# Unit 0's row maxima over three PSUM banks, with the pieces around them in another order, in an attention and mixture-of-experts kernel

## The chip, the cores and the metric

One Trainium2 chip, all 8 cores, one program without any exchange between them. Each core computes 256 of the 2048 tokens. The metric is device time in microseconds of the slowest core.

## The reference

One pre-norm layer over x of 2048 tokens by 128 in float32: `x = x + attention(layernorm(x))`, then `x = x + ffn(layernorm(x))`.

```python
q, k, v = x @ Wq.T + bq, x @ Wk.T + bk, x @ Wv.T + bv        # 16 heads of 8
scores = einsum('bihd,bjhd->bhij', q, k) / scale
logits = li[:, :, None, :] + lj[:, None, :, :] + rel_b       # 3 relation classes
bias = einsum('bijk,hk->bhij', softmax(logits), logical_bias)
weights = softmax(scores + sigmoid(x @ gate_W.T + gate_b) * bias)
out = einsum('bhij,bjhd->bihd', weights, v) @ Wo.T + bo
# ffn: router x@Wr1+br1 -> layernorm -> gelu -> @Wr2+br2 -> softmax, top 2 of 8 experts, renormalized
# expert: x1, x2 = split(x @ W1[e] + b1[e]); y = (x1 * gelu(x2)) @ W2[e] + b2[e]; sum of weight * y
```

## The kernel before, in words

Every engine's program is written out by hand, and semaphores join them: what an engine does next is the order of its own calls in the source, and a step moves only where that text or one of a few tables moves it (`MAXIMA_AT`, `ROUTE_AT`, `LAST_AT`, `CAP_AT`, `WARM`). Each engine runs its list strictly in order, so a wait holds all that is behind it.

*Prologue.* Four chunks of 512 tokens (`FC` = 4) are normalized, transposed (`xT`), turned into keys (`kh`, `kl` for high and low halves, stacked by DMA into `kst`), values (`V`) and relation logits. PE makes three rows of logits per chunk, `logits(c, r)` (L1294, 128x512 in fp32, into banks 0 to 3 in turn); ScalarE takes eight exponentials of them per chunk (`relation_exps(c, t)`, L688, semaphore `ex`), VectorE and GpSimd sum them (`sums`, L948 and L552) and cap them (`cap`, L956), and ScalarE turns sums into probabilities by a logarithm, an exponential and a cast (`probabilities`, L694, L700, L705). Their halves go to DRAM and come back as the bias "stack" (`pst`), through SP's queue. `values(c)` is four matmuls on PE (L1302) and a copy to `V` on ScalarE (L714); two banks, 7 and 4, are used in turn.

*Maxima of unit 0.* A unit is 64 own tokens with 16 heads; there are 4. Softmax needs a bound of every row of scores: 32 products per unit (`MAXS`, L1310) of 128x512, of each of which VectorE takes the maximum (L961 for unit 0, L968 later). A product may overwrite its bank only when the maximum is taken (`mxused`). VectorE's `shift(0)` (L978), PE's `shift_transpose(0)` (L1342) and `shift_rows(0)` on both engines bring the result into the operand `qb`. `keep_busy` (L1332) issues products into a bank that nobody reads; their counts stand in `WARM`.

*Steps.* A step is 128 keys of one unit, 16 to a unit, 64 in all. PE adds the bias from the stack (L1356) and the products (L1399) in one of two score banks, ScalarE takes the exponential (L782), PE multiplies by V two steps later (L1444). The maxima of units 1 to 3 are spread over the steps by `maxima_jobs`. At fixed steps of the next unit the finished unit's output goes from PE (`outputs`, L1454) to VectorE (`normalize`: a reciprocal, two multiplications L1000, a bias addition L1006), PE (`out_transpose`, L1459), ScalarE (`copy_transposed`, L795) and PE (`out_project`, L1466). Step 12 is the first to need the last quarter of the first stack (`st_late`).

*Router and experts.* For the first 128 tokens the router runs beside the steps of units 2 and 3 at the steps of `ROUTE_AT`; its weights are transposed and b2 added between loop and experts. GpSimd meanwhile splits W1 into halves (L631, L633, L635). The tail, 64 hidden blocks for 8 experts and two token tiles (L1513, L833, L1156, L1527), follows, with the second tile's router at the places of `LAST_AT`.

Of the kernel before, what the change touches and what calls it, by code (L numbers as in the profile page):

```python
# [18 lines left out]
ALU = mybir.AluOpType  # L19
# [3 lines left out]
P = 128  # L23
# [25 lines left out]
IB = 8  # L49
# [23 lines left out]
LATER = [("wvT", D), ("woT", GH * D), ("bv", VP * HD), ("bo", D), ("diag", IB), ("wr1", R1), ("br1", R1), ("lns", R1), ("lnb", R1),  # L73
# [124 lines left out]
def layer(nc, sb, sem, g):  # L198
# [4 lines left out]
    with ExitStack() as ctx:  # L203
# [75 lines left out]
                 "exps", "av", "osb", "o_ps", "den", "att", "attb", "aT_ps", "aT", "y_ps", "bo", "y", "st",  # L279
# [24 lines left out]
        TRANSPOSED = VALUES = (7, 4)  # L304
# [3 lines left out]
        BUSY_BANKS = (7, 3)  # L308
# [45 lines left out]
        with nc.Block() as block:  # L354
# [295 lines left out]
            def _(act):  # L650
# [61 lines left out]
                def values(c):  # L712
                    act.wait_ge(s["v_ps"], c + 1)
                    nc.scalar.copy(V[:, CT * c:CT * (c + 1), :, 0:VW - 1],  # L714
                                   banks[VALUES[c % 2]].rearrange("p (t g n) -> p t g n", t=CT, g=H // VH)).then_inc(s["v"], 1)
# [29 lines left out]
                values(0)  # L745
                values(1)
                for t in range(QT):
                    relation_exps(2, t)
                values(2)
# [23 lines left out]
                relation_exps(3, 0)  # L773
                probabilities(0, 1, QUARTERS[0])
                values(3)
# [95 lines left out]
            def _(dve):  # L871
# [86 lines left out]
                def maxima(lo, hi):  # L958
                    for m in range(lo, min(hi, MAXS)):
                        dve.wait_ge(s["mxs"], m + 1)  # L960
                        nc.vector.reduce_max(mx[:, m:m + 1], psM[:, m % 2, :], AX_X).then_inc(s["mxused"], 1)  # L961
# [834 lines left out]
```

## Time and profile before

| | us |
|---|---|
| median of 3 runs (lowest, highest) | 237.14 (236.96, 240.11) |
| the profiled execution | 235.53 |
| its span on the slowest core (core 2) | 233.7 |
| spans of the 8 cores | 225.3 to 233.7 |
| busy on core 2: PE, VectorE, ScalarE, GpSimd | 195.7, 159.1, 150.1, 100.3 |

The page in 40 slices of 5.84 us, each digit the busy share in tenths; PEclk is the granted clock of TensorE:

```profile
PE   0189695878799899389889899999997969999995
...
PEclk9999997695555799959999999999999999999999
```

Slices 6 to 13 (35 to 82 us) are the later prologue and the first steps, slice 17 is step 12, and from slice 32 on it is the experts. The rows of timelines give for each group of instructions the start and the time from first start to last end, and in brackets how long the engine sat idle before and what ended that.

### The profile page before, as it was taken

The numbers are of one execution on the slowest core, as the hardware profiler recorded it, in microseconds if no ns is written. First come the engines' busy times: TensorE is split into PE (matmuls) and PEld (weight loads), VectorE is DVE, ScalarE is ACT, GpSimd is POOL, SyncE is SP. The second block draws the span as 40 slices with busy tenths as digits, with TensorE's granted clock in tenths as the row PEclk, the third lists the DMA queues.
The fourth block names the chain that finished last, engine by engine and source line by source line (L and its number), as shares of the span: only waits on it lengthen the run. The fifth ranks groups of instructions, "written<-read, shape, count | busy, mean of one in ns | idle before, by whom it ended". The sixth has DMA issues, their size and how long they took to land.

```text
span 233.7 us, 7976 instructions; the slowest of 8 cores (225.3 to 233.7 us)
## 1 busy us (share of the span) xinstructions
PE 195.7 (84%) x3372; PEld 133.1 (57%) x3372; DVE 159.1 (68%) x391; ACT 150.1 (64%) x257; POOL 100.3 (43%) x110
## 2 busy tenths in 40 slices
PE   0189695878799899389889899999997969999995
PEld 0155221433134566157557666776665659999994
DVE  0965477674663889357879888995377487778663
ACT  2336999474482789618957676677885855555562
POOL 8920456634199228566144003339197473120000
PEclk9999997695555799959999999999999999999999
DMA  7600919047103402374466566254454830000000
GB/s 186 171 1 0 134 31 127 1 100 189 27 17 95 117 23 48 88 172 127 97 153 146 122 174 139 83 169 119 168 150 123 190 101 4 4 0 14 1 3 11
DMA packets 17427, 21.19 MB, mean 91 GB/s; under 512 B 3504, under 2 KB 11184, under 8 KB 16944
## 3 DMA queue, kind: packets, MB, share of 16 engines
q1 hardware_dynamic: 17248, 20.22, 36.3%
q8 instruction: 26, 0.43, 0.9%
q10 hardware_dynamic: 144, 0.47, 0.8%
q14 instruction: 9, 0.07, 0.1%
HBM read 14.72 MB, written 4.39 MB: 82 GB/s over the span
## 4 chain that ended last, share of the span: by engine, by line
PE 57%; DVE 19%; ACT 10%; DMA 6%; issue 6%; POOL 1%; DVEq 0%; ACTq 0%; SPq 0%; POOLq 0%
PE psO L1444 9%; PE psM L1527 6%; PE psS L1356 6%; PE psM L1310 6%; PE psS L1513 5%; PE psS L1399 5%; DVE mx L968 5%; PE psS L1294 5%; ACT xn L782 3%; DVE mx L961 3%; DMA xs<-x 2%; DMA pst<-p_parts 2%; DMA p_parts<-pp 2%; PE psM L1263 2%; PE psX L1302 2%
## 5 line engine op out<-in xcount | busy, mean ns | idle before, releaser
L782 ACT ACTIVATE xn<-psS 128x1024 f32<-128x1024 f32 x64 | 65.1, 1023 | 26.6 <-PE psS L1356 26.1
L968 DVE TENSOR_REDUCE mx<-psM 128x1 f32<-128x512 f32 x92 | 59.0, 686 | 15.0 <-PE psM L1310 14.1
L1310 PE MATMUL psM<-kst,qb 64*128 64x512 f16 x124 | 47.2, 429 | 10.9 <-DVE mx L961 8.2
L1444 PE MATMUL psO<-xn,V 128*17 128x128 f32 x1024 | 42.5, 284 | 0.7 <-issue 0.6
L1399 PE MATMUL psS<-qb,kst 64*128 64x128 f16 x512 | 37.2, 224 | 0.9 <-issue 0.6
L1356 PE MATMUL psS<-acur,pst 48*128 48x64 f16 x768 | 32.2, 196 | 6.2 <-issue 4.7
L1356 PEld LDWEIGHTS psS<-acur,pst 48*128 48x128 f16 x768 | 22.0, 97 | 18.3 <-issue 14.5
L961 DVE TENSOR_REDUCE mx<-psM 128x1 f32<-128x512 f32 x32 | 20.8, 686 | 12.7 <-PE psM L1310 12.2
L1444 PEld LDWEIGHTS psO<-xn,V 128*17 128x17 f32 x1024 | 23.1, 99 | 9.8 <-issue 3.9
L1310 PEld LDWEIGHTS psM<-kst,qb 64*128 64x128 f16 x124 | 11.0, 97 | 26.8 <-DVE mx L961 15.4
L1399 PEld LDWEIGHTS psS<-qb,kst 64*128 64x128 f16 x512 | 25.2, 98 | 1.4 <-issue 0.7
L833 ACT ACTIVATE G<-psS,b1s 128x128 f32<-128x128 f32 x43 | 15.5, 367 | 10.4 <-DVE hid L1156 5.1
L552 POOL TENSOR_TENSOR prob<-prob,ex 128x1024 f32<-128x1024 f32 x6 | 14.5, 2422 | 17.0 <-ACT ex L688 17.0
L562 POOL TENSOR_TENSOR pp<-prob,pp 128x512 f16<-128x512 f32 (+1 forms) x7 | 16.8, 2404 | 11.7 <-ACT pp L705 11.4
L1527 PE MATMUL psM<-pst,hid 128*128 128x128 f32 x128 | 21.1, 289 | 0.6 <-DVE xs L1169 0.3
L1513 PE MATMUL psS<-xp,prob 128*128 128x128 f16 x258 | 19.9, 219 | 0.0
L1156 DVE SCALAR_TENSOR_TENSOR hid<-psS,b1s,G 128x128 f32<-128x128 f32 x43 | 14.6, 348 | 6.5 <-ACT G L833 5.7
L1527 PEld LDWEIGHTS psM<-pst,hid 128*128 128x128 f32 x128 | 16.7, 191 | 1.4 <-issue 1.0
L1294 PE MATMUL psS<-xT,dJb 128*128 128x512 f32 x24 | 16.1, 770 | 1.6 <-DVE qud L938 1.6
L1513 PEld LDWEIGHTS psS<-xp,prob 128*128 128x128 f16 x258 | 16.7, 98 | 0.6 <-issue 0.2
L631 POOL TENSOR_SCALAR xT<-xT 128x1024 f32<-128x1024 f32 x4 | 4.2, 1044 | 21.6 <-DMA xT<-w 21.6
L688 ACT ACTIVATE ex<-psS,turn 128x512 f32<-128x512 f32 x16 | 10.3, 707 | 3.5 <-PE psS L1294 3.5
(213 smaller groups left out, 314.1 us busy)
## 6 DMA issues: line engine op xcount, KB each, us to landing
p_parts<-pp SPq DMA_DIRECT2D x7, 512.0 KB, 4.2
pst<-p_parts SPq DMA_DIRECT2D x10, 256.0 KB, 3.8
xs<-w SPq DMA_DIRECT2D x8, 256.0 KB, 4.3
xT<-w SPq DMA_DIRECT2D x8, 256.0 KB, 4.0
pst<-w SPq DMA_DIRECT2D x4, 512.0 KB, 4.3
pst<-p_parts SPq DMA_DIRECT2D x14, 128.0 KB, 2.9
kst<-pst SPq DMA_DIRECT2D x12, 128.0 KB, 4.5
xs<-x SPq DMA_DIRECT2D x4, 256.0 KB, 5.8
```

The costliest lines, as they stand in the source:

```text
L562: nc.gpsimd.tensor_tensor(a[:, first:end, 1, cols], prob[:, t, c, first:end, cols], a[:, first:end, 0, cols], ALU.subtract).then_inc(s["lo ...
L782: nc.scalar.activation(ET[:, k % 2, :], psS[:, k % 2, :], ACT.Exp).then_inc(s["exps"], 1)
L833: nc.scalar.activation(G[:, n % PACE, :], banks[X2_BANKS[n % PACE]][:, 0:P], ACT.Gelu_apprx_tanh, bias=b1s[:, e, FT + ft:FT + ft + 1], sca ...
L961: nc.vector.reduce_max(mx[:, m:m + 1], psM[:, m % 2, :], AX_X).then_inc(s["mxused"], 1)
L968: nc.vector.reduce_max(mx[:, job.m:job.m + 1], max_banks[job.bank], AX_X).then_inc(s["mxused"], 1)
L1294: nc.tensor.matmul(banks[row % 4], dJb[:, r, :], xT[:, cols(c)], start=True, stop=True).then_inc(s["b_ps"], 1)
L1310: nc.tensor.matmul(out, qb[side, n, gr].rearrange("p z i -> p (z i)"), kst[side, gr, cols(c)], start=True, stop=True).then_inc(s["mxs"], 1)
L1356: return nc.tensor.matmul(score_bank(k, v).rearrange("p (h i) -> p h i", h=HPS)[:, :, at:at + IB], stacks[t, c][side, b, jj * P:(jj + 1) * P],
L1399: ins = nc.tensor.matmul(score_bank(k, v)[:, gr * P:(gr + 1) * P], kst[side, gr, j * P:(j + 1) * P], qb[side, n, gr].rearrange("p z i -> p ...
L1444: ins = nc.tensor.matmul(psO[32 * r:32 * r + VW, a * P:(a + 1) * P], V[:, j, at, :], ET[:, k % 2, at * P:(at + 1) * P], start=j == 0 and a ...
L1513: ins = nc.tensor.matmul(banks[bank][:, 0:P], w1p[:, e, wpart, here], xp[:, xpart, t, :], start=k == 0, stop=k == 2)
L1527: ins = nc.tensor.matmul(banks[SUM_BANK][:, 0:P], hid[:, to % 2, ft, :], w2s[:, e, ft, :], start=ft == 0, stop=ft == FT - 1)
```

## The change

- Unit 0's maxima use three banks (`max_banks`: the two of `psM` and `psX`), so values have only bank 4 (`VALUE_BANK`) and each `values(c)` on PE waits for the copy of the one before.
- The calls on PE between the first maxima and the loop stand in another order, as do ScalarE's. VectorE takes maxima 2 and 3 ahead of the second relation sum, has the last cap behind the shift rows, and copies the last chunk's values (`last_values`), which ScalarE did.
- The dummy products among the last maxima go to bank 0: four ahead of `values(3)` and two behind each of the last three, where there were one each behind three of them.
- `normalize` of a unit in the loop is spread over three steps; `out_transpose` is at the unit's step 6 instead of 4, `out_project` at 8 instead of 6. The value bias is added by ScalarE in `copy_transposed`, two operations with a bias by partition in place of one copy and VectorE's addition.
- Most of the router's steps for the first tile are three steps earlier (its statistics two later); weights and b2 stand inside the loop, at steps 62 and 63.

```diff
-        TRANSPOSED = VALUES = (7, 4)
+        TRANSPOSED = (7, 4)
+        VALUE_BANK = 4
-        BUSY_BANKS = (7, 3)
+        BUSY_BANKS = (0, 3)
...
                 def copy_transposed(n):
...
-                    nc.scalar.copy(attT[:, :, w * UQ:(w + 1) * UQ],
-                                   psX[0:VP * HD, 2 * P:3 * P].rearrange("p (z i) -> p z i", z=GH)).then_inc(s["aT"], 1)
+                    for z in range(GH):
+                        nc.scalar.activation(attT[:, z, w * UQ:(w + 1) * UQ],
+                                             psX[0:VP * HD, 2 * P + z * UQ:2 * P + (z + 1) * UQ], ACT.Identity,
+                                             bias=C("bv")[0:VP * HD, z:z + 1]).then_inc(s["aT"], 1)
...
+                def last_values():
+                    dve.wait_ge(s["v_ps"], FC)
+                    nc.vector.tensor_copy(V[:, CT * (FC - 1):, :, 0:VW - 1], banks[VALUE_BANK]...)
...
                 low_keys(3)
+                maxima(2, 4)
                 sums(1)
-                maxima(2, CAP_AT[0])
+                maxima(4, CAP_AT)
                 cap(2)
-                maxima(CAP_AT[0], CAP_AT[1])
-                cap(3)
-                maxima(CAP_AT[1], MAXS)
+                maxima(CAP_AT, MAXS)
                 shift(0)
+                last_values()
                 shift_rows(0)
+                cap(3)
...
                     if n > 0 and j == OUTPUTS_AT:
-                        normalize(n - 1)
+                        output_sums(n - 1)
+                    if n > 0 and OUTPUTS_AT < j <= OUTPUTS_AT + GH:
+                        divide(n - 1, j - OUTPUTS_AT - 1)
...
-                        if m >= 2:
-                            pe.wait_ge(s["mxused"], m - 1)
-                        max_product(0, m, psM[:, m % 2, :])
+                        if m == THIRD:
+                            pe.wait_ge(s["kl"], 3)
+                        if m >= len(max_banks):
+                            pe.wait_ge(s["mxused"], m - len(max_banks) + 1)
+                        max_product(0, m, max_banks[m % len(max_banks)])
...
-OUTPUTS_AT, OUT_TRANSPOSE_AT, PROJECT_AT = 2, 4, 6
+OUTPUTS_AT, OUT_TRANSPOSE_AT, PROJECT_AT = 2, 6, 8
...
-CAP_AT = (24, 29)
-WARM = (1, 3, 4, 0)
+CAP_AT = 25
+WARM = (2, 3, 4, 4)
```

ScalarE's calls after `probabilities(0, 0)` were values(0), values(1), relation_exps(2, 0), (2, 1), values(2), top_columns(0), relation_exps(3, 0), a quarter of probabilities, values(3), relation_exps(3, 1). They are now values(0), relation_exps(2, 0), values(1), relation_exps(2, 1), top_columns(0), relation_exps(3, 0), values(2), the quarter, relation_exps(3, 1).

PE, second half of unit 0's maxima, before (`dJb` marks logits, `wvT` in `cst` with `xT` values, `kst,qb` a maximum's product, `kst` alone a dummy):

```order
L1310 MATMUL psM<-kst,qb 128x512 x3
L1294 MATMUL psS<-xT,dJb 128x512
L1310 MATMUL psM<-kst,qb 128x512 x3
L1294 MATMUL psS<-xT,dJb 128x512
L1310 MATMUL psM<-kst,qb 128x512 x3
L1302 MATMUL psO<-cst,xT 128x128 x4
L1310 MATMUL psM<-kst,qb 128x512
L1332 MATMUL psX<-kst 128x512
```

and in the changed kernel:

```order
L1310 MATMUL psS<-xT,dJb 128x512
L1326 MATMUL psM<-kst,qb 128x512
L1326 MATMUL psX<-kst,qb 128x512
L1326 MATMUL psM<-kst,qb 128x512 x2
L1318 MATMUL psO<-cst,xT 128x128 x4
L1326 MATMUL psX<-kst,qb 128x512
L1326 MATMUL psM<-kst,qb 128x512 x2
L1350 MATMUL psS<-kst 128x512 x4
L1318 MATMUL psO<-cst,xT 128x128 x4
L1326 MATMUL psX<-kst,qb 128x512
L1350 MATMUL psS<-kst 128x512 x2
```

Every third product goes to `psX`, four dummies stand ahead of the last values, and two behind each of the last products.

VectorE in unit 3, before (`den` and `att` are unit 2's output, L1006 its bias, `hr` the router's hidden layer):

```order
L996 RECIPROCAL den<-psX 128x8
L1000 TENSOR_TENSOR att<-psX,den 64x64 x2
L1006 TENSOR_TENSOR att<-att,cst 128x64
L1034 TENSOR_TENSOR xp<-xT,xp 128x128
L1039 TENSOR_TENSOR hr<-psM,cst 128x64
```

and in the changed kernel:

```order
L1051 TENSOR_TENSOR hr<-psM,cst 128x64
L1053 BN_STATS stats<-hr 128x6
L1056 BN_AGGR mv<-stats 128x2
L122 TENSOR_SCALAR var<-mv 128x1
L1004 RECIPROCAL den<-psX 128x8
L173 TENSOR_SCALAR newton<-rstd,var 128x1
L175 TENSOR_SCALAR newton<-newton 128x1
L177 TENSOR_SCALAR rstd<-rstd,newton 128x1
L1071 TENSOR_SCALAR hr<-hr,mv,rstd 128x64
L1073 TENSOR_TENSOR hr<-hr,cst 128x64
L1075 TENSOR_TENSOR hr<-hr,cst 128x64
L1081 TENSOR_TENSOR hu<-hr 128x64
```

The two divisions of unit 2 now stand behind the router's normalization (two rows further, after L1083 and L1085), and the bias is gone.

## Rows read from the trace of the kernel before

**Rows 1.** The spans of the cores, with the mean granted clock of each.

```profile
core 1: 229.7 us, clock 0.948
core 2: 233.7 us, clock 0.912
```

**Rows 2.** Core 2, timeline of PE: start us, us, instructions, [idle <-releaser].

```profile
33.52 1.13 PE L1294 MATMUL psS<-xT,dJb 128*128 128x512 f32 x2
37.70 0.42 PE L1310 MATMUL psM<-kst,qb 64*128 64x512 f16 x1 [3.06 <-DVE mx L961]
...
46.55 0.39 PE L1310 MATMUL psM<-kst,qb 64*128 64x512 f16 x1 [0.78 <-DVE mx L961]
...
56.14 2.08 PE L1294 MATMUL psS<-xT,dJb 128*128 128x512 f32 x2
...
72.34 1.91 PE L1332 MATMUL psS<-kst 128*128 128x512 f16 x4
```

**Rows 3.** Windows, core 0, then 2: busy us by engine, PEclk, DMA share, GB/s.

```profile
42.00:62.00 20.00, 15.79 (x63) 7.13 (x62) 14.77 (x24) 12.67 (x24) 10.87 (x6) 0.94 0.38 92
...
52.00:74.00 22.00, 19.40 (x48) 7.49 (x47) 13.09 (x21) 11.75 (x24) 13.56 (x9) 0.50 0.33 84
...
38.80:44.50 5.70, 5.70 (x16) 2.99 (x16) 2.50 (x5) 4.64 (x6) 3.06 (x3) 0.50 0.46 36
```

**Rows 4.** Timeline of VectorE in the prologue, core 2 twice, then core 1.

```profile
36.96 2.67 DVE L961 TENSOR_REDUCE mx<-psM 128x1 f32<-128x512 f32 x4
...
54.85 2.08 DVE L961 TENSOR_REDUCE mx<-psM 128x1 f32<-128x512 f32 x3 [1.85 <-PE psM L1310]
...
37.94 1.70 DVE L948 TENSOR_TENSOR prob<-prob,ex 128x1024 f32<-128x1024 f32 x1 [1.49 <-ACT ex L688]
```

**Rows 5.** Core 1: prologue window, a V copy; the page's row of logits' exponentials.

```profile
40.30:68.00 27.70, 20.36 (x75) 8.49 (x76) 20.55 (x35) 20.86 (x34) 17.97 (x10) 0.90 0.43 81
...
50.05 0.59 ACT L714 COPY V<-psO 128x512 f32<-128x512 f32 x1 [3.37 <-PE psO L1302]
...
L688 ACT ACTIVATE ex<-psS,turn 128x512 f32<-128x512 f32 x16 | 10.3, 707 | 3.5 <-PE psS L1294 3.5
```

**Rows 6.** ScalarE's exponentials of steps 0 and 12: core 1 twice, core 2 twice.

```profile
73.07 1.02 ACT L782 ACTIVATE xn<-psS 128x1024 f32<-128x1024 f32 x1 [2.08 <-PE psS L1356]
...
98.27 1.02 ACT L782 ACTIVATE xn<-psS 128x1024 f32<-128x1024 f32 x1 [3.69 <-PE psS L1356]
...
75.70 1.02 ACT L782 ACTIVATE xn<-psS 128x1024 f32<-128x1024 f32 x1 [2.04 <-PE psS L1356]
...
102.95 1.02 ACT L782 ACTIVATE xn<-psS 128x1024 f32<-128x1024 f32 x1 [5.76 <-PE psS L1356]
```

**Rows 7.** Core 2: PE at step 12, and the first stack's last reads.

```profile
99.95 0.37 PE L1356 MATMUL psS<-acur,pst 48*128 48x64 f16 x6 [4.70 <-issue]
...
54.51 1.35 SPq L393 DMA_DIRECT2D pst<-p_parts  x2
```

**Rows 8.** Core 2: bias additions (ns min/median/max), ScalarE behind unit 0.

```profile
L1006 DVE TENSOR_TENSOR att<-att,cst x4: 226/470/902, 115.4 to 190.6; 128x64 f32<-128x64 f32 x4
...
118.91 0.26 ACT L795 COPY attT<-psX 64x128 f32<-64x128 f32 x1 [1.66 <-PE psX L1459]
```

**Rows 9.** Core 4, end of the loop: PE before the weights, and a window.

```profile
181.65 0.38 PE L1490 MATMUL psM<-cst,wts 128*8 128x128 f32 x1 [3.18 <-DVE wts L1136]
...
180.00:186.00 6.00, 4.35 (x31) 3.74 (x32) 4.32 (x12) 1.93 (x6) 1.57 (x1) 0.51 0.32 88
```

**Rows 10.** Core 2, router in unit 3: VectorE, GpSimd, ScalarE; and step 63.

```profile
171.45 1.99 DVE L1059 TENSOR_SCALAR hr<-hr,mv,rstd 128x64 f32<-128x64 f32 x1
...
171.25 2.13 POOL L635 TENSOR_TENSOR prob<-xs,prob 128x1024 f16<-128x1024 f32 x1
...
178.31 0.26 ACT L811 ACTIVATE hu<-hu 128x64 f32<-128x64 f32 x1 [1.89 <-DVE hu L1073]
...
185.31 1.02 ACT L782 ACTIVATE xn<-psS 128x1024 f32<-128x1024 f32 x1 [0.27 <-PE psS L1356]
```

More of the change, by code:

```diff
@@ L714, in values @@
                     nc.scalar.copy(V[:, CT * c:CT * (c + 1), :, 0:VW - 1],
-                                   banks[VALUES[c % 2]].rearrange("p (t g n) -> p t g n", t=CT, g=H // VH)).then_inc(s["v"], 1)
+                                   banks[VALUE_BANK].rearrange("p (t g n) -> p t g n", t=CT, g=H // VH)).then_inc(s["v"], 1)
                 root(0)
@@ L745, in _ @@
                 values(0)
+                relation_exps(2, 0)
                 values(1)
-                for t in range(QT):
-                    relation_exps(2, t)
-                values(2)
+                relation_exps(2, 1)
                 def top_columns(n):
@@ L773, in _ @@
                 relation_exps(3, 0)
+                values(2)
                 probabilities(0, 1, QUARTERS[0])
-                values(3)
                 relation_exps(3, 1)
@@ L1222, in _ @@
                         weigh(0)
-                copy_weights(0)
+                    if k == ROUTE_AT["copy_weights"]:
+                        copy_weights(0)
                 add_b2(0)
@@ L1296, in values @@
                 def values(c):
-                    if c >= 2:
-                        pe.wait_ge(s["v"], c - 1)
+                    if c > 0:
+                        pe.wait_ge(s["v"], c)
                     else:
-                        pe.wait_ge(s["kl"], c + 3)
+                        pe.wait_ge(s["kl"], FC)
                     for t in range(CT):
-                        ins = nc.tensor.matmul(banks[VALUES[c % 2]][:, t * P:(t + 1) * P],
+                        ins = nc.tensor.matmul(banks[VALUE_BANK][:, t * P:(t + 1) * P],
                                                xT[:, (CT * c + t) * P:(CT * c + t + 1) * P], C("wvT"), start=True, stop=True)
@@ L1549, in _ @@
                 logits(1, 1)
+                maxima(2, 3)
                 logits(1, 2)
-                maxima(2, 4)
+                maxima(3, 5)
                 logits(2, 0)
-                maxima(4, 6)
+                maxima(5, 7)
                 logits(2, 1)
-                maxima(6, 8)
+                maxima(7, 8)
                 pe.wait_ge(s["later"], 16)
@@ L1560, in _ @@
                 maxima(10, 13)
-                values(1)
-                maxima(13, 16)
                 logits(3, 0)
                 pe.wait_ge(s["k_in1"], K_INS)
-                maxima(16, 19)
-                values(2)
-                maxima(19, 22)
-                logits(3, 1)
-                maxima(22, 25)
-                logits(3, 2)
-                maxima(25, 28)
+                maxima(13, 17)
+                values(1)
+                maxima(17, 20)
+                logits(3, 1)
+                maxima(20, 22)
+                logits(3, 2)
+                maxima(22, 26)
+                values(2)
+                maxima(26, 29)
+                pe.wait_ge(s["ex"], EXPS * (FC - 1))
+                keep_busy(BUSY_BANKS[0], WARM[3])
                 values(3)
-                pe.wait_ge(s["v"], FC - 1)
-                keep_busy(BUSY_BANKS[0], WARM[3])
-                for m in range(28, MAXS):
+                for m in range(29, MAXS):
                     maxima(m, m + 1)
-                    if m < MAXS - 1:
-                        keep_busy(BUSY_BANKS[0], WARM[0])
-                pe.wait_ge(s["v"], FC)
+                    keep_busy(BUSY_BANKS[0], WARM[0])
                 pe.wait_ge(s["v_ones"], 1)
@@ L1675, in maxima_jobs @@
 def maxima_jobs():
-    at, done, used = [[] for _ in range(STEPS)], MAXS, [MAXS - 1, MAXS, 0]
+    at, done, used = [[] for _ in range(STEPS)], MAXS, [MAXS, MAXS, MAXS]
     for n in range(1, UNITS):
```

57 lines of the change are left out of this document (30 added, 27 removed).

## The prediction, made before the changed kernel had run

> **What bounds the kernel now.** I read the spans of the cores first. The time is that of the slowest of eight; core 2 is it with 233.7 us and a mean granted clock of 0.912, core 1 has 229.7 and 0.948 [rows 1]. The spread starts before the first step of the loop (step 0; its first exponential of scores is ACT line L782): on core 1 that is at 73.07 us, on core 2 at 75.70 [rows 6].
>
> Next the timeline of PE on core 2 [rows 2]. Unit 0's maxima use two banks. PE makes two products, an interleaved fp32 group (L1294 or L1302) and a third product, which must wait until VectorE has read the first: 0.78 us each time. Before that comes one long wait, 3.06 us, while VectorE does the relation sums ahead of maxima that could already be read. The group costs about 1.1 us at full clock and 2.0 at half (1.13 and 2.08). The windows [rows 3] show what follows: on core 0 the stretch 42 to 62 has a granted clock of 0.94, on core 2 the stretch 52 to 74 has 0.50, the 1.2 GHz level. There VectorE idles 1.85 us before each run of three reductions [rows 4], though one reduction takes 0.6 us (four in 2.67 with overlap). So the prologue is bound by a two-bank exchange between PE and VectorE, with ScalarE behind it (it idled 3.37 us before one V copy [rows 5]).
>
> Behind it are four smaller places: a wait of PE for the late quarter of the stack at step 12, 4.70 us on core 2 [rows 7]; the outputs of unit 0, where VectorE's bias addition took up to 0.90 us and ScalarE waited 1.66 us for the transpose of what it fed [rows 8]; the end of the loop, where PE waited 3.18 us on core 4 for the router's weights and ran at 0.51 of the clock around it [rows 9]; and the router's normalization [rows 10].
>
> **The prologue, worked on core 1**, which starts its second relation sum latest (37.94 us [rows 4]). From 40.3 to 68.0 VectorE is busy 20.55 us and ScalarE 20.86 us [rows 5], so both could finish well before 68.
> VectorE: two maxima (2 and 3) go ahead of the sum, where it stood idle (−1.2), and the last cap goes behind the shift rows (−0.6): 18.75 us. The third bank holds a reduction's input during each 1.1 us group, so most waits go. Left over by order: logits(3,1) needs the exponentials of row 7, after ScalarE's values(0), four exponentials, values(1) and one more. These are seven operations of 0.59 to 0.71 us, which overlap by about 0.1 [rows 5], some 4 us behind the casts, while VectorE has reductions to do for only 2: about 1.9 us idle; the dummy products among the last maxima add about 1.3 (four ahead of values(3), two behind each, 0.22 us apiece, an estimate: half of the 0.48 that four at half clock took each [rows 2], rounded down). So the shift ends at 40.3 + 18.75 + 3.2 = 62.2; a step-by-step walk through the waits gives 61.3, and I take 61.3 to 62.2.
> ScalarE: one V copy goes to VectorE (−0.5 net of overlap), 0.5 stays as a wait: 40.3 + 20.9 = 61.2. Both chains meet.
> From there to step 0's exponential core 1 needed 5.1 us after its last exponential of logits (which ended shortly before 68.0), part of it at half clock. At full clock I count dummy products 0.7, transposes 0.5, shift rows 0.7, products and the other side's biases 1.3: 3.2. Between 3.2 and 5.1 I take 3.5. The V copy (0.6) lies under dummies and transposes, the cap (0.6) behind the shift rows under PE's products.
> Step 0 on core 1: about **64.8 us instead of 73.07, 8.3 earlier**. Core 2 comes out of that sum 3.3 us sooner (36.96 [rows 4] against 40.3), so 61.5 instead of 75.70: the late core becomes core 1. The stack for step 0 is no obstacle: its last reads are issued by 55.9 on core 2 [rows 7] and need 2 to 3 us.
>
> **Steps 0 to 12.** The late quarter hangs on ScalarE's pieces at steps 0 to 5, then GpSimd, a write and two reads; none of it moves against step 0. Core 1 takes 25.2 us, core 2 27.25 (102.95 − 75.70) [rows 6]. I keep 25.2, core 1's own: step 12 at 90.0. The wait stays.
>
> **From step 12 to the end** core 1 takes 229.7 − 98.27 = 131.4 us.
> Outputs: the bias addition leaves VectorE (0.23 to 0.90 [rows 8]) and divisions fall between maxima, so unit 0's hand-over no longer starves PE: −1.4. ScalarE gets two 64-column operations for one copy, three times in the loop: +0.25 each, +0.7. Still one wait per unit for the transpose.
> Router: PE no longer waits for weights ahead of unit 3's outputs. Gain 1.0 us on core 2, 3.18 plus some 2 of half clock on core 4 [rows 9]; core 1 at the low end, −1.5. The two small matmuls, the copy and the b2 addition leave the tail for the loop, −0.5 in one, +0.3 in the other.
> Sum 131.4 − 2.4 = **129.0**.
> Core 1's span: 64.8 + 25.2 + 129.0 = 219.0. The profiled execution took 235.53 for a span of 233.7, so 1.8 lies around it: 220.8. The median of the runs shown, 237.14, is 1.6 above that execution: **222 us**.
>
> **A rule against the change.** The router's chain of VectorE moves ahead of the two divisions of unit 2, and out_transpose at step 54 waits for these. One of its 64-column operations took 1.99 us, beside a 2.13 us GpSimd operation [rows 10]; the bias addition, as wide, took between 0.23 and 0.90 [rows 8]. With six such operations and three narrower ones the chain can thus last some 2 us (at 0.23) or 6.9 (171.45 to 178.31). It starts at about step 51 and PE reaches the transpose 3 steps later; steps 12 to 63 took 82.4 us on core 2 (102.95 to 185.31 [rows 6, 10]), 1.6 each, so after 4.8 us: a stall of nothing to 2 us. Against it stands the 1.89 us that ScalarE waited for the same chain before [rows 10]. I take zero net. The Trainium skill, SBUF — State Buffer, section "SBUF: two separate sides", has an exclusive lock: a VectorE operation with two SBUF inputs blocks while GpSimd reads. By it the weights' split on GpSimd would hold this chain wherever they meet, and the stall would be the 2 us.
>
> **Rivals.**
> *A, the forecast, 0.50*: 217 to 226.
> *B, one fall of the clock on a late core, 0.20*: three banks still leave waits (1.3 us at logits(3,1), the wait for the last exponentials), and core 2 stayed at 0.50 with PE busy 19.40 of 22 us. Against it: 38.8 to 44.5 on core 2, PE busy 5.70 of 5.70, ended back at full clock (the product at 46.55 takes 0.39 us) [rows 2, 3], and with three banks PE at half clock never stops. Price: half the 10 us in question, 5 us, 227. The Trainium skill, TensorE: Matmul & The Clock Gate, section on psum-queue depth-cycling, reports a matmul kernel whose clock oscillates because cycling through PSUM banks idles PE briefly and often; this is that case.
> *C, the stack, 0.12*: all cores now write at once, and core 1's 25.2 becomes core 2's 27.25 or one worse; with a fall of the clock at the wait, +4: 226.
> *D, the router's chain stalls PE, 0.11*: +2 and a spell of half clock, 225.
> *E, slower, 0.04*: the whole prologue from 40 us runs at 1.2 GHz. PE's work there is 8 groups of 2.0 us, about 20 product slots of 0.54, 15 dummies of 0.5 and 2.0 of transposes: 36 us, so step 0 on core 1 comes at 79, 6 later than now; with core 2's 27.25 and 131.4 the span is 237.7, the time 241. It decides where the granted clock of 40 to 62 is under 0.55. The dummies alone are 7.5 us of it.
> *F, no gain, 0.03*: step 0 comes early, but the stack for step 8 or 12 is bound to DMA and not to step 0, and gives it back: 236.
>
> **Numbers.** 222. The range 216 to 229 holds A, nearly all of B, C and D (low end: the 3.2 us instead of 3.5 behind the shift, and the router's full 5 us on the last core). About 2% (4.7 us) is what a measurement of this kernel tells from no change. Faster by more: A, C, D and nearly all of B, 0.91; within: F and the tails, 0.06; slower: the worse half of E and the unforeseen, 0.03.
>
> **What would show it.** Right: step 0 at 61 to 65 us on all cores, less than 4 us apart; no wait of over 2 us of PE between 34 and 58; VectorE's shift at 58 to 62; granted clock over 0.9 from 35 to 60; still a 3 to 5 us wait at step 12; no wait of ScalarE of over 1.5 us for unit 0's transpose; no wait for the weights at the loop's end. Wrong: a window of 0.5 in the prologue (B, E), the first biases of step 0 waiting for a DMA (C), PE idle at step 54 (D).

## The result, and the profile after

The changed kernel takes 229.89 us (median of 4 runs, 228.77 to 232.8), the kernel before, on the same chip, 237.05. The ratio is 0.9682, with a 95% interval of 0.9584 to 0.978: faster by 3.2%. The forecast was 222 us with a range of 216 to 229, so the time lies 0.9 us above the range, and about half of the gain is missing. Some executions of either kernel come out some per cent slower, with a lower clock on one die; the medians are over all runs, the ratios leave those out.

The cores' spans in the profiled execution (228.77 us), with the mean granted clock:

```profile
core 1: 225.4 us, clock 0.962
core 2: 226.3 us, clock 0.940
...
core 4: 227.0 us, clock 0.947
```

Against rows 1 the span of core 1 is 4.3 us shorter, that of core 2 7.4. To see where, I cut each core's span by the start of the first exponential of scores (ACT L782) of a step, and average over the eight cores. "Sum" is the start of VectorE's second relation sum, "shift" the start of its L986 (L978 before).

| us, mean of 8 cores (lowest to highest) | before | after |
|---|---|---|
| sum | 36.2 | 36.3 |
| from sum to shift | 31.6 (28.6 to 36.5) | 27.0 (26.5 to 29.4) |
| step 0 starts at | 73.1 (69.8 to 78.8) | 66.4 (64.7 to 68.4) |
| steps 0 to 12 | 24.8 (22.5 to 27.2) | 27.4 (24.8 to 29.5) |
| steps 12 to 32 | 35.0 | 33.2 |
| steps 32 to 48 | 25.4 | 26.1 |
| steps 48 to 63 | 21.5 (20.1 to 24.1) | 24.1 (22.3 to 26.0) |
| step 63 to the end | 50.2 | 47.1 |
| span | 230.0 | 224.4 |

So 6.7 us came from the prologue, 1.8 from steps 12 to 32 and 3.1 from the tail. 2.6 went back in steps 0 to 12, 0.7 and 2.6 in steps 32 to 63.

**The prologue.** The timeline of core 1 (start, us, engine, line; in brackets the idle time before and what ended it):

```profile
51.80 2.77 DVE L958 TENSOR_SCALAR prob<-prob 128x1024 f32<-128x1024 f32 x1
...
61.88 0.44 DVE L986 TENSOR_REDUCE shpad<-mx 64x8 f32<-64x32 f32 x2
...
63.79 2.15 DVE L958 TENSOR_SCALAR prob<-prob 128x1024 f32<-128x1024 f32 x1
...
55.23 0.39 PE L1326 MATMUL psM<-kst,qb 64*128 64x512 f16 x1 [2.69 <-DVE mx L963]
...
57.10 1.92 PE L1318 MATMUL psO<-cst,xT 128*128 128x128 f32 x8
...
67.31 0.39 PE L1326 MATMUL psM<-kst,qb 64*128 64x512 f16 x1 [2.02 <-DVE mx L976]
...
51.69 2.34 POOL L553 TENSOR_TENSOR prob<-prob,ex 128x1024 f32<-128x1024 f32 x1
...
63.05 2.35 POOL L553 TENSOR_TENSOR prob<-prob,ex 128x1024 f32<-128x1024 f32 x1
...
54.61 1.15 ACT L695 ACTIVATE prob<-prob 128x512 f32<-128x512 f32 x2 [1.77 <-DVE prob L958]
...
64.89 1.02 ACT L782 ACTIVATE xn<-psS 128x1024 f32<-128x1024 f32 x1 [0.75 <-PE psS L1374]
```

L958 is cap, a minimum with a constant, from SBUF to SBUF. Here cap(2) takes 2.77 us and cap(3) 2.15. Each starts while a GpSimd addition (L553) runs, and ends about half a microsecond behind it (54.57 against 54.03, 65.94 against 65.40). All eight cores have cap(2) at 2.75 to 2.78 us; cap(3) takes 2.15 to 2.23 on six of them, and 0.73 and 0.99 on cores 2 and 6, where steps 0 to 8 take 13.4 and 13.7 us instead of 16.2 to 17.0. In the kernel before, core 1 had both caps at 0.7 us, the second right behind such an addition, not in it:

```profile
59.25 0.68 DVE L956 TENSOR_SCALAR prob<-prob 128x1024 f32<-128x1024 f32 x1
...
64.01 0.69 DVE L956 TENSOR_SCALAR prob<-prob 128x1024 f32<-128x1024 f32 x1 [0.15 <-POOL prob L552]
...
61.61 2.36 POOL L552 TENSOR_TENSOR prob<-prob,ex 128x1024 f32<-128x1024 f32 x1 [4.22 <-ACT ex L688]
```

On four cores, 2, 3, 4 and 6, the second cap already took 1.66 us before the change, beside a GpSimd subtraction. Core 2:

```profile
67.26 1.66 DVE L956 TENSOR_SCALAR prob<-prob 128x1024 f32<-128x1024 f32 x1
```

Behind cap(2) PE waits 2.69 us for a maximum, and then computes the last values in 1.92 us, where the group at full clock takes 1.16. Behind cap(3) PE waits 2.02 us in step 0. That the caps cost something was in the prediction, at 0.6 us each; that they can last four times as long was not.

**Step 12** still waits for the late quarter of the stack, as rows 7 had it. Core 1:

```profile
87.13 0.77 SPq L394 DMA_DIRECT2D pst<-p_parts  x2
...
89.99 0.37 PE L1374 MATMUL psS<-acur,pst 48*128 48x64 f16 x6 [4.17 <-DMA pst<-p_parts]
```

**The router.** The timeline of core 4 around step 54, and the windows of that core (us, busy time and count of PE, PEld, DVE, ACT, POOL, then PE's granted clock, DMA share, GB/s):

```profile
162.42 0.30 PE L1477 MATMUL psX<-cst,att 128*64 128x128 f32 x1 [2.14 <-DVE att L1010]
...
176.44 0.27 PE L1508 MATMUL psM<-cst,wts 128*8 128x128 f32 x1 [1.51 <-DVE wts L1148]
...
156.33 0.97 DVE L1071 TENSOR_SCALAR hr<-hr,mv,rstd 128x64 f32<-128x64 f32 x1
157.33 0.23 DVE L1073 TENSOR_TENSOR hr<-hr,cst 128x64 f32<-128x64 f32 x1
157.59 2.05 DVE L1075 TENSOR_TENSOR hr<-hr,cst 128x64 f32<-128x64 f32 x1
159.68 0.97 DVE L1081 TENSOR_TENSOR hu<-hr 128x64 f32<-128x64 f32 x1
...
161.90 0.47 DVE L1010 TENSOR_TENSOR att<-psX,den 64x64 f32<-64x64 f32 x2
...
157.34 2.22 POOL L636 TENSOR_TENSOR prob<-xs,prob 128x1024 f16<-128x1024 f32 x1
159.52 1.05 POOL L632 TENSOR_SCALAR xT<-xT 128x1024 f32<-128x1024 f32 x1
```

```profile
160.00:170.00 10.00, 7.25 (x186) 4.70 (x176) 4.35 (x8) 4.94 (x9) 8.03 (x6) 0.83 0.67 203
```

Two equal products of 64 columns, L1073 and L1075, take 0.23 and 2.05 us: the second stands beside the GpSimd subtraction. The divisions (L1010) come behind all of it, PE waits 2.14 us for them, and the granted clock of the ten microseconds around is 0.83.

**The outputs.** The wait went as forecast: ScalarE waits 0.59 or 0.60 us for unit 0's transpose on every core, where it was 1.66 or 1.67 before. Core 1:

```profile
110.92 0.51 ACT L796 ACTIVATE attT<-psX,cst 64x64 f32<-64x64 f32 x2 [0.59 <-PE psX L1477]
```

### The profile page after: what moved, and what is told of

Its sections match the earlier page's. It is cut to its first block, busy times and chain, and to the rows that moved or that the text cites. A ratio compares the mean times of both kernels' runs of the same rounds, so it can differ in the third digit from the quotient of the medians.

```text
span 227.0 us, 7989 instructions; the slowest of 8 cores (221.6 to 227.0 us)
## 1 busy us (share of the span) xinstructions
PE 190.5 (84%) x3379; PEld 132.6 (58%) x3379; DVE 161.4 (71%) x388; ACT 150.1 (66%) x260; POOL 100.4 (44%) x110
## 4 chain that ended last, share of the span: by engine, by line
PE 53%; DVE 20%; ACT 12%; DMA 7%; issue 6%; POOL 1%; DVEq 0%; ACTq 0%; SPq 0%; POOLq 0%
PE psO L1462 10%; PE psM L1545 6%; PE psS L1531 6%; PE psS L1374 6%; DVE mx L976 5%; PE psS L1417 5%; PE psS L1310 3%; PE psM L1326 3%; DMA pst<-p_parts 3%; ACT xn L782 3%; DMA xs<-x 2%; PE psM L1279 2%; DVE prob L958 2%; DMA p_parts<-pp 2%; ACT ex L689 2%
## 5 line engine op out<-in xcount | busy, mean ns | idle before, releaser
L782 ACT ACTIVATE xn<-psS 128x1024 f32<-128x1024 f32 x64 | 65.3, 1023 | 28.1 <-PE psS L1374 27.4
L976 DVE TENSOR_REDUCE mx<-psM 128x1 f32<-128x512 f32 x92 | 59.0, 685 | 11.8 <-PE psM L1326 10.9
L1326 PE MATMUL psM<-kst,qb 64*128 64x512 f16 x114 | 43.8, 400 | 7.2 <-DVE mx L963 4.4
L1462 PE MATMUL psO<-xn,V 128*17 128x128 f32 x1024 | 43.4, 290 | 0.0
L1374 PEld LDWEIGHTS psS<-acur,pst 48*128 48x128 f16 x768 | 22.1, 97 | 16.2 <-issue 9.2
L1462 PEld LDWEIGHTS psO<-xn,V 128*17 128x17 f32 x1024 | 23.6, 100 | 9.7 <-issue 4.1
L563 POOL TENSOR_TENSOR pp<-prob,pp 128x512 f16<-128x512 f32 (+1 forms) x7 | 16.8, 2409 | 13.7 <-ACT pp L706 13.4
L835 ACT ACTIVATE G<-psS,b1s 128x128 f32<-128x128 f32 x43 | 15.5, 367 | 10.6 <-PE psS L1531 5.5
L1531 PE MATMUL psS<-xp,prob 128*128 128x128 f16 x258 | 21.2, 228 | 0.0
L1531 PEld LDWEIGHTS psS<-xp,prob 128*128 128x128 f16 x258 | 17.7, 102 | 1.2 <-issue 0.8
L553 POOL TENSOR_TENSOR prob<-prob,ex 128x1024 f32<-128x1024 f32 x6 | 14.1, 2353 | 5.4 <-ACT ex L689 5.4
L1310 PE MATMUL psS<-xT,dJb 128*128 128x512 f32 x24 | 13.1, 634 | 3.2 <-DVE qud L940 1.7
L963 DVE TENSOR_REDUCE mx<-psM 128x1 f32<-128x512 f32 x22 | 14.5, 683 | 1.0 <-PE psM L1326 0.8
L835 ACT ACTIVATE G<-psO,b1s 128x128 f32<-128x128 f32 x21 | 7.7, 366 | 6.5 <-DVE hid L1168 4.2
```

The source lines that it names most:

```text
L563: nc.gpsimd.tensor_tensor(a[:, first:end, 1, cols], prob[:, t, c, first:end, cols], a[:, first:end, 0, cols], ALU.subtract).then_inc(s["lo ...
L782: nc.scalar.activation(ET[:, k % 2, :], psS[:, k % 2, :], ACT.Exp).then_inc(s["exps"], 1)
L835: nc.scalar.activation(G[:, n % PACE, :], banks[X2_BANKS[n % PACE]][:, 0:P], ACT.Gelu_apprx_tanh, bias=b1s[:, e, FT + ft:FT + ft + 1], sca ...
L976: nc.vector.reduce_max(mx[:, job.m:job.m + 1], max_banks[job.bank], AX_X).then_inc(s["mxused"], 1)
L1310: nc.tensor.matmul(banks[row % 4], dJb[:, r, :], xT[:, cols(c)], start=True, stop=True).then_inc(s["b_ps"], 1)
L1326: nc.tensor.matmul(out, qb[side, n, gr].rearrange("p z i -> p (z i)"), kst[side, gr, cols(c)], start=True, stop=True).then_inc(s["mxs"], 1)
```

## The experiments

Theory L: a VectorE operation from SBUF to SBUF that meets a running GpSimd operation waits until it ends, and its row shows the wait as duration. (The last section has the operations that it turned out not to hold for.) The change moved such pairs onto each other, in three places: cap(2), cap(3), and the router's chain. Rivals: the last transfers bind step 12 whatever happens earlier; the clock or PE's own work sets the end of the prologue; the router's move is itself a loss. All tables here use the cuts of the table above; times of one set share a chip and its runs of the kernel before (236.8, 237.7 and 236.6 us).

**1. GpSimd waits for cap(2).**

```
                 queries(1)
+                pool.wait_ge(s["sum0"], 3)
                 sums(0, 3)
```

> The changed kernel with one wait added: GpSimd starts its sum of fourth-chunk exponentials (sums(0, 3)) only when VectorE's cap(2) is done. Nothing is moved on any other engine. Theory L (lock): cap(2), 0.69 us by itself, took 2.77 us (51.80 to 54.5 on core 1) because it had to wait for GpSimd's 2.34 us addition that started at 51.69; so here cap(2) takes 0.7 us, PE's 2.69 us wait ahead of the product at 55.23 shrinks below 1 us, ScalarE's 1.77 us wait at 54.61 goes, and step 0 comes 1.5 to 2.1 us earlier (core 1 at 62.8 to 63.4), the time 1 to 2 us below the changed kernel's 229.9. Rival S (slow instruction, or bank traffic of VectorE's own): cap(2) still takes 2.7 us, nothing moves. Rival M (the matmul clock and the dummy products set the end of the prologue): cap(2) is short but step 0 stays at 64.5 to 65.

Measured: 225.39 us, ratio 0.953 (0.9431 to 0.963). Core 1:

```profile
52.48 0.68 DVE L959 TENSOR_SCALAR prob<-prob 128x1024 f32<-128x1024 f32 x1
...
61.10 1.34 DVE L959 TENSOR_SCALAR prob<-prob 128x1024 f32<-128x1024 f32 x1
...
53.24 2.36 POOL L553 TENSOR_TENSOR prob<-prob,ex 128x1024 f32<-128x1024 f32 x1 [0.84 <-DVE prob L959]
...
53.82 0.39 PE L1327 MATMUL psM<-kst,qb 64*128 64x512 f16 x1 [0.60 <-DVE mx L964]
...
55.01 1.05 PE L1319 MATMUL psO<-cst,xT 128*128 128x128 f32 x8
```

cap(2) takes 0.68 us (on all eight cores), PE's wait is 0.60, and the values group runs at full clock. From sum to shift it is 22.9 us on every core instead of 27.0, from sum to step 0 26.2 instead of 30.2. That is more than expected (I had said 1.5 to 2.1 us earlier): the wait had cost clock behind it as well. From 40 to 64 us the granted clock is 1.00 on every core here; in the changed kernel each core had a stretch of 6 us between 52 and 64 at 0.50 to 0.81. So neither PE's own work nor a fall of the clock by itself set the end of the prologue. cap(3), now at another moment, takes 1.34, and steps 0 to 12 take 25.6 instead of 27.4. By the medians an added wait on one engine made the kernel 4.5 us faster. The interval just touches that of the changed kernel (0.9584 to 0.978), but all four runs, 223.41 to 225.69, lie below all of its four.

**2. cap(3) ahead of the last three maxima**, as before the change.

```
-                maxima(CAP_AT, MAXS)
+                maxima(CAP_AT, 29)
+                cap(3)
+                maxima(29, MAXS)
                 shift(0)
                 last_values()
                 shift_rows(0)
-                cap(3)
```

> The changed kernel with cap(3) back where the kernel before had it on VectorE: ahead of the last three maxima of unit 0, instead of behind the shift rows. There GpSimd is idle on core 1 (54.03 to 57.38) and VectorE too (2.48 us). Theory L: behind the shift rows cap(3) waited for a GpSimd addition (2.15 us) and held up the clearing of the output bank and the first maxima of unit 1; early it takes 0.7 us, PE's 2.02 us wait in step 0 falls under 0.7 us, steps 0 to 8 take 15.0 us or less on core 1 instead of 17.0, the pieces of ScalarE and the write of the late quarter come 1.3 us earlier after step 0, and the wait at step 12 follows: time 1 to 2 us lower. Rival W (step 12 is bound by transfers that all cores start together): steps 0 to 8 are shorter, but the wait at step 12 grows by the same amount and the time is that of the changed kernel within 0.5 us.

Measured: 226.64 us, 0.9586 (0.9488 to 0.9684); the interval overlaps that of the changed kernel, so the stages tell here, not the time. Steps 0 to 8 take 13.4 us on seven cores instead of 16.2 to 17.0 on six; from sum to step 0 it stays at 29.5, as on those six. On core 1 cap(2) still takes 2.78 us (beside an addition) and cap(3) 0.68 (beside none), PE's wait in step 0 is 0.63:

```profile
54.09 2.78 DVE L958 TENSOR_SCALAR prob<-prob 128x1024 f32<-128x1024 f32 x1
...
59.19 0.68 DVE L958 TENSOR_SCALAR prob<-prob 128x1024 f32<-128x1024 f32 x1
...
53.98 2.35 POOL L553 TENSOR_TENSOR prob<-prob,ex 128x1024 f32<-128x1024 f32 x1
```

Steps 0 to 12 fall to 24.7, so step 12 follows step 0 and the rival of the transfers falls.

**3 and 4. The divisions ahead of the router's chain; the router at its old steps.** The cut below is of 3. In 4 the numbers of `ROUTE_AT` are those of the kernel before, except for the two of the statistics, and the transpose of the weights, their copy and the product with b2 stand behind the loop again.

```
                         output_sums(n - 1)
+                        if n == 3:
+                            for z in range(GH):
+                                divide(n - 1, z)
```

> The changed kernel with both divisions of unit 2 directly behind its reciprocal, ahead of the router's normalization on VectorE (units 0 and 1 as changed). Theory D: the 2.1 us that PE waited for att at step 54 on cores 1 and 4 are the router's chain in front of the divisions (156.33 to 161.9 on core 4, six operations beside GpSimd's 2.2 us subtraction); here that wait is under 0.3 us, no window of 0.83 follows at 160 to 170, and the time is 1.5 to 2.5 us lower. Rival G (what is saved is paid at the next dependence): ScalarE then waits longer for the router's chain at its gelu exponential or PE longer for the weights (1.5 us before), and the time changes by less than 0.7 us.

> The changed kernel with the router of the first query tile where the kernel before had it (normalization of tokens at step 46, of the router at 53, weights at 63, transpose of the weights, their copy and the product with b2 behind the loop; only its two first steps stay at 41 and 43, since the residual they need has moved to step 40). It prices the whole of the router's move. My sum had it at 1.5 us of gain. If that was right this kernel is 1.5 to 2 us slower than the changed one. Theory D (its gain at the loop's end is spent at step 54): equal within 0.7 us, with PE's wait for att gone and a wait of 2 to 3 us for the weights behind the loop. If the move cost more than it gave: 1 us faster or more.

Measured: 229.64 us, 0.969 (0.9537 to 0.9842), and 229.31 us, 0.9719 (0.9531 to 0.9907), neither to be told from the changed kernel. In the first the wait for att is gone on every core, and the one for the weights has grown from 1.51 to 5.49 us on core 4 (1.1 to 4.9 on the others, 0 to 2.0 in the changed kernel), beside collisions like this one:

```profile
174.31 0.37 PE L1511 MATMUL psM<-cst,wts 128*8 128x128 f32 x1 [5.49 <-DVE wts L1148]
...
167.08 2.19 DVE L1116 TENSOR_TENSOR pairs<-pairs,same 128x64 f32<-128x64 f32 x1
...
167.05 2.13 POOL L636 TENSOR_TENSOR prob<-xT,prob 128x1024 f16<-128x1024 f32 x1
```

So rival G holds: what the order saves, the same chain takes at its next dependence. In the second, steps 48 to 63 fall from 24.1 to 21.8 us and the tail grows from 47.1 to 49.8. The router's move, which I had at 1.5 us of gain, shifts a cost from the tail into the loop and is worth nothing that can be measured.

**5. GpSimd's splits of the weights held**, on top of 1.

```
                 def split_w1(e):
                     raw = w1raw[e % 2]
+                    if e in (4, 5, 6):
+                        pool.wait_ge(s[("h0", "hg0", "w0")[e - 4]], (9, 1, 1)[e - 4])
```

> e1_gpsimd_waits with GpSimd's splits of the weights of experts 4, 5 and 6 each held until a part of the router's chain on VectorE is done (until the product ahead of the gelu exponential, until the gelu, until the routing weights); nothing else moves. In e1 the last 16 steps took 21.8 to 26.5 us by core (cores 3 and 2), and the operations of the chain that took 1 to 2.2 us instead of 0.2 each lay beside a running GpSimd subtraction. Theory L (VectorE's SBUF operation waits for the GpSimd operation that is running): no operation of the chain up to the weights takes over 1.1 us, PE's waits for att and for the weights (3.2 and 1.5 us on core 2 of e1) shrink below 1 us each, steps 48 to 63 take 21.5 to 23 us on every core, and the time is 2 to 4 us below e1's 225.4, so 221.5 to 223.5, on the forecast of 222. Rival T (the held splits come too late or meet VectorE in the tail): the loop is shorter but the tail of 46.9 us grows by 1 to 3 us, time 223 to 226. Rival P (PE itself is the bound of the last 16 steps, and the scatter is its clock): steps 48 to 63 still scatter over 4 us.

Measured: **220.71 us**, 0.9279 (0.9183 to 0.9375), clear of 1's interval. The first six operations of the chain took 5.6 us on core 4 after (156.33 to 161.98); here they take 1.6:

```profile
152.87 0.31 DVE L1074 TENSOR_SCALAR hr<-hr,mv,rstd 128x64 f32<-128x64 f32 x1
153.22 0.23 DVE L1076 TENSOR_TENSOR hr<-hr,cst 128x64 f32<-128x64 f32 x1
153.48 0.23 DVE L1078 TENSOR_TENSOR hr<-hr,cst 128x64 f32<-128x64 f32 x1
...
154.37 0.47 DVE L1013 TENSOR_TENSOR att<-psX,den 64x64 f32<-64x64 f32 x2
...
163.19 1.15 DVE L1110 TENSOR_TENSOR pairs<-lgt 128x64 f32<-128x64 f32 x1
```

```profile
160.00:170.00 10.00, 9.64 (x300) 6.69 (x292) 4.07 (x16) 7.69 (x10) 6.57 (x6) 1.00 0.52 159
```

On all eight cores PE waits for neither att nor weights, and on core 4 the clock stays at 1.00. One operation still met the end of a split (1.15 us, slightly over my bound of 1.1). Steps 48 to 63 take 20.4 to 20.6 us on five cores, 24.0 on the worst, 21.3 in the mean (23.8 in 1); the tail is 46.9, so the holds cost nothing there. Steps 32 to 48, though, take 27.1 instead of 26.0. On core 7 a new place shows, the normalization of tokens beside the split of expert 2 (L1044, 0.34 us alone, 2.06 here), and PE waits 1.76 us for unit 3's shift behind it:

```profile
142.50 2.06 DVE L1044 TENSOR_SCALAR xn<-xs,mv,rstd 128x128 f32<-128x128 f32 x1
...
142.34 2.13 POOL L639 TENSOR_TENSOR prob<-xs,prob 128x1024 f16<-128x1024 f32 x1
...
146.48 0.63 PE L1363 MATMUL psX<-cst,shpad 128*128 128x128 f32 x4 [1.76 <-DVE shpad L989]
```

**6. No dummy products** (WARM all 0), on top of 1.

> e1_gpsimd_waits with all dummy products of the prologue left out (the four ahead of the last values, two behind each late maximum, three and four around the shift's transposes). Theory K (they only keep the clock up, and cost about 1 us between the last maxima): the shift comes 0.5 to 1 us earlier after the second relation sum (22.0 to 22.4 us instead of 22.9), but the granted clock falls to 0.5 behind the idle time around 58 to 64 us and the next steps run at half speed until it returns, so steps 0 to 8 take 2 to 4 us longer on some cores and the time is 1 to 3 us above e1. Rival: the three banks already keep PE busy enough, no fall of the clock, and the time is 0.5 to 1 us below e1.

Measured: 225.13 us, 0.9486 (0.9391 to 0.9581): the same as 1, neither theory's number. Both halves of theory K are there: the shift comes 0.9 us earlier (22.0), and steps 0 to 8 take 15.5 us instead of 14.2. Between them, from shift to step 0, it takes 4.3 us instead of 3.3, so step 0 comes no earlier than in 1 (26.3 and 26.2 from the sum). The equal times price the dummies only roughly: steps 48 to 63 take 25.9 us in this trace and 23.8 in that of 1. Core 4, from 64 to 70 us, where the same window of 1 has 1.00:

```profile
64.00:70.00 6.00, 5.35 (x82) 3.62 (x86) 4.76 (x8) 3.49 (x5) 4.53 (x4) 0.51 0.32 91
```

**7. Two banks**, on top of 1: `max_banks[m % 2]` on both engines, the order kept (and the table by which unit 1's first maxima wait for these banks changed to match).

> e1_gpsimd_waits with unit 0's maxima going round two banks instead of three, in the changed order of pieces and with the same dummy products. It prices the third bank itself. My prediction had it remove nearly all of PE's 0.8 us waits ahead of each third product: if the bank is what brought the gain, the shift comes 4 to 8 us later after the second relation sum (27 to 31 us instead of 22.9), the clock has windows of 0.5 in 40 to 62 on some cores, and the time is 229 to 234. Rival O (the order of pieces, two maxima ahead of the second relation sum and fewer behind each logits group, brought most of it): under 2 us later, and 225 to 227.5.

Measured: four runs from 227.36 to 237.26 us, too far apart for a ratio. The trace is that of the longest. From sum to shift it is 27.5 to 28.9 us on seven cores, 4.6 to 6.0 more than with three, PE on core 1 waits 0.39 to 0.78 us ahead of most third products, and on core 4 it is 37.2 us, with this window:

```profile
42.00:52.00 10.00, 8.44 (x20) 3.10 (x20) 4.94 (x8) 5.87 (x9) 7.77 (x4) 0.50 0.32 46
```

With the wait of 1 and the new order alone the mean is 28.9 us; the kernel before had 31.6, and the third bank brings it to 22.9. So the bank brought most of the prologue's gain. It keeps the clock as well: in the five traces with three banks and the wait of 1 (1, 5, 6, 8, 9) no core takes over 23.9 us. That does not rest on this one trace: from 40 to 46 us the granted clock is 0.60 to 0.72 on the cores of the kernel before and 0.51 to 0.79 here, but 1.00 on seven cores of the changed kernel (0.83 on core 2) and on all of 1.

**8. Both caps** (1 and 2 together).

> e1_gpsimd_waits and e2_cap3_early together: GpSimd's addition waits for cap(2), and cap(3) stands ahead of the last three maxima. In e1 cap(3) behind the shift rows no longer met an addition on most cores (steps 0 to 8 took 14.0 us), in e2 it took 13.4. Theory L: now the addition ends at about 54.7 on core 1 and ScalarE's casts, and so GpSimd's subtractions, come near 55.5, where cap(3) stands at 55 to 56: if it falls between them steps 0 to 8 take 13.4 us and the time is 0.3 to 0.6 us below e1; if it meets the addition or a subtraction the shift comes 1 to 2 us later and the time is up to 1 us above e1.

Measured: 224.28 us, 0.9438 (0.9342 to 0.9534). Both caps take 0.68 or 0.69 us on every core, steps 0 to 8 take 13.4 us on seven, and the shift stays at 22.9. Against 1 the intervals overlap.

**9. All of it, and two more splits held** (expert 2 until the tokens are normalized, 3 until their low parts are made).

> A version meant to beat both kernels: e8_both_caps (GpSimd's addition waits for cap(2), cap(3) ahead of the last three maxima) with the splits of the weights of experts 2 to 6 held: expert 2 until the tokens of the first tile are normalized, expert 3 until their low parts are made, 4 to 6 as in e5_split_held. In e5 the token normalization, 0.34 us by itself, took 2.06 us on core 7 and 2.17 on core 2, beside the split of expert 2, and the shift of unit 3 behind it kept PE waiting 1.8 us; steps 32 to 48 took 25.4 to 28.9 us. Theory L: the normalization takes 0.3 to 0.4 us on every core, steps 32 to 48 take 25.4 to 26.5, steps 0 to 8 13.4; e5 220.7 less 0.6 for cap(3) less 1 to 2 on the slow cores: 218 to 219.5. Rival T (the splits, now later, hold up the first experts of the tail, or meet VectorE there): the tail grows above 47.5 us and the time stays at 220 to 222.

Measured: 221.24 us (217.97 to 221.94), 0.9285 (0.92 to 0.9371): faster than both kernels, not to be told from 5. The token normalization takes 0.34 us on every core, and steps 32 to 48 take 25.4 to 26.1 us instead of 25.4 to 29.0. What remains is scatter over steps 48 to 63 (20.4 to 24.8 us by core), whose cause I have not tested.

**10. The holds of 5 alone, on the changed kernel.**

> The changed kernel with only the three holds of e5_split_held on GpSimd (experts 4, 5, 6), and without the wait for cap(2). It takes the router's collisions out of the changed kernel and leaves those of the prologue. If the two are separate costs, it gains what e5 gained over e1 (225.4 to 220.7, 4.7 us): 224.5 to 226.5, with step 0 still at 29.6 us behind the second relation sum and steps 48 to 63 at 20.4 to 22.5 us. Rival: the slow core of the changed kernel is set by other things than the router's chain, and the gain is under 2 us.

Measured: 225.28 us, 0.9569 (0.9499 to 0.964). PE waits for neither att nor weights on any core, steps 48 to 63 fall from 24.1 to 21.9 us, and the prologue is as after (from sum to step 0 30.0). So the caps and the router's chain are separate costs: by the medians 4.5 and 4.6 us, with 9.2 for both in 5. The sizes are rough. By the ratios they are 3.6, 2.7 and 9.5 us of some 237; the intervals of 1 and of 10 each overlap that of the changed kernel, and only that of 5 is clear of it.

**11. The outputs' part of the change alone, on the kernel before.**

> The kernel before with one part of the change alone: the outputs' normalization one operation per step, the value bias on ScalarE, transpose at the sixth and projection at the eighth step of a unit (the router's first two steps move by 2 with them). My sum had this part at -1.4 +0.7 = -0.7 us. If so: 235.5 to 237, PE's 0.91 us waits for maxima at steps 18 to 20 and ScalarE's 1.66 us wait for the transpose gone, steps 12 to 32 shorter by 0.5 to 1.5 us. Rival N (these waits were not on the path, PE has work queued): steps 12 to 32 unchanged and the time within 0.5 us of before. Rival R: the bias and the divisions now stand behind maxima one step apart and the transpose is later, so ScalarE and PE lose at the unit's end: 238 or more.

Measured: 234.52 us, 0.9971 (0.9864 to 1.0079). Steps 12 to 32 fall from 35.0 to 33.2 us, the 1.8 us that the changed kernel has too. By the time alone it can't be told from nothing: the cores' starts of step 0 (70.2 to 77.1) are wider apart than this.

**12. The holds of 5 alone, on the kernel before.**

> The kernel before with only the three holds on GpSimd (experts 4, 5, 6, by the same conditions). There the router's chain ran later, at steps 53 to 63, beside splits as well: on core 4 one product of 8 columns took 1.93 us and PE waited 3.18 us for the weights behind the loop, then ran at about half clock. Theory L: the chain has no operation over 1.1 us up to the weights, the wait for the weights falls below 1 us, and the time is 2 to 4 us lower, 233 to 235.5. Rival T: here the chain ends at the loop's end, so the held split of expert 6 and the load of 7 behind it come too late for the tail, which grows by as much.

Measured: 235.72 us, 0.9995 (0.9937 to 1.0054): nothing. The wait for weights is under 0.4 us on every core, but now the split of expert 6 meets the value bias of unit 3 (L1008), which the change has taken off VectorE, and PE waits 2.0 us for it on all eight cores. Core 3:

```profile
185.85 1.83 DVE L1008 TENSOR_TENSOR att<-att,cst 128x64 f32<-128x64 f32 x1
...
185.48 2.12 POOL L637 TENSOR_TENSOR prob<-xs,prob 128x1024 f16<-128x1024 f32 x1
...
187.74 0.30 PE L1461 MATMUL psX<-cst,att 128*64 128x128 f32 x1 [2.02 <-DVE att L1008]
```

Steps 48 to 63 are 1.0 us shorter, the tail 0.7 longer. A form of rival T: not late weights, but the next victim.

## Why the prediction was wrong, step by step

- **The prologue's mechanism was right.** Without the collision (1) from sum to step 0 it is 26.2 us; the forecast was 64.8 − 37.94 = 26.9. Shift to step 0 was 3.5 forecast; on core 1 it is 3.0 after and 3.3 in 1. The 17 dummy products were counted as 15 in rival E.
- **That step 0 of core 1 came at 64.89 us, as forecast (64.8), is luck.** Its second sum began at 35.27 us in this execution, 2.7 earlier than the 37.94 of the trace before, and from there it took 29.6 us instead of 26.9. The two misses cancel. Core 2, put at 61.5, came at 68.40.
- **The step that failed first is the duration of the caps in the walk on VectorE.** I took cap(2) as part of 18.75 us, at 0.6 to 0.7. It measured 2.77, and with the lower clock behind it step 0 came 4.0 us later than in 1 (mean). The walk followed each engine's order and its waits, but not which GpSimd operation the earlier exponentials would bring beside which VectorE operation. The sign was in the trace before: there the second cap took 1.66 us on four cores. The walk was made on core 1, which had none of it.
- **"The cap (0.6) behind the shift rows under PE's products" failed.** It took 2.15 us there, ahead of unit 1's first maxima.
- **"None of it moves against step 0" failed by the same cap.** Steps 0 to 12 took 27.4 us in the mean and 28.1 on core 1, not 25.2 (24.7 in 2). The stack itself was as predicted: the wait at step 12 is 4.17 us on core 1.
- **The rule against the change, taken at zero net, was the place of the second loss.** Rows 10 had the pair of 1.99 and 2.13 us, and the prediction named the stall of up to 2 us and its windows of lower clock as rival D with 0.11. It came on cores 1 and 4 (1.9 and 2.1 us; on core 4 the clock is 0.83 from 160 to 170 us). Holding the splits gives 3 to 5 us (10 against after). By the Trainium skill, SBUF — State Buffer, "SBUF: two separate sides", the side that starts first holds the shared port pair for its whole instruction, VectorE's claim arising with two SBUF inputs or in a 2-port mode. The rows agree with the wait, for the product with two SBUF inputs (L1075, 2.05 us) and for the cap, which has one and a constant (2.77 us); no row shows in which mode the cap ran. I used the lock for the router's chain and did not ask which other operations fall under it.
- **The router's gain of 1.5 us** is not to be seen (4: 229.31 us with the router at its old steps, 229.89 as changed). **The outputs** were sized at −0.7 and give 1.8 in steps 12 to 32 (11).
- **One core was taken for eight.** The 131.4 us from step 12 were core 1's; before they run from 128.5 to 135.8 by core, after from 127.4 to 134.3 (130.5 in the mean, 132.4 on core 1; the forecast was 129.0), and core 4 with 134.3 sets the end. By my own list, the signs of rival B appeared too, most on cores 2 and 6 (58 to 64 us at 0.50 and 0.57), behind cap(2)'s stall and not behind the bank exchange.

## What to carry to other kernels

When a schedule is moved, lay GpSimd's new row beside VectorE's, and list VectorE's elementwise operations with only SBUF operands and more than one column: each may last as long as the GpSimd operation it meets. An operation of which two equal copies take 0.23 and 2.05 us in one trace is not slow, it is waiting. A semaphore that makes GpSimd start late cost nothing that shows where its result was wanted late, and the four such waits of 5 gave 9.2 us, where the change gave 7.2. Look where the delayed operation lands: on the kernel before, three of the same waits gave nothing (12), as they moved a split onto the next such operation.

## What the runs showed of the hardware that I had not expected

- The wait stands inside the VectorE row (cap 0.68 to 2.78 us, token normalization 0.34 to 2.06), with no idle time before it. Several kinds of GpSimd operation do it: addition, subtraction, scaling (L1081, 0.97 us, beside the scaling at 159.52) and cast (before, core 1: L1069, 1.07 us, at 169.62 beside the cast at 169.58).
- Reductions from PSUM, the V copy from PSUM (0.69 beside the scaling at 62.04) and the divisions with one PSUM operand (0.47) kept their durations beside GpSimd.
- So did some operations from SBUF to SBUF: a scaling of one column (L175, 0.16 us beside the GpSimd scaling of 1.04 us at 155.10; 0.15 in 5, beside none) and the reciprocal of 64 columns (L1093, 0.55 us beside the cast of 1.04 us at 165.39; 0.55 in 5). Core 4 of the changed kernel:

```profile
155.89 0.16 DVE L175 TENSOR_SCALAR newton<-newton 128x1 f32<-128x1 f32 x1
...
165.41 0.55 DVE L1093 RECIPROCAL hu<-hu 128x64 f32<-128x64 f32 x1
```

- It works both ways: where a cap was under way, GpSimd's addition took 2.78 us instead of 2.35 (1, core 1, at 61.86).
- Behind a stall of PE of 2.67 us core 2 was at the 1.2 GHz level from 58 to 64 us; without the stall (1) every core kept 1.00 there. The 17 dummy products cost 0.9 us ahead of the shift, and save 1.0 from there to step 0 and 1.3 in steps 0 to 8.
